# One loop for time mixing and router: mixes folded into doubled projection weights, reciprocal by a seed and a Newton step, numerator formed on TensorE

### What does this kernel compute?

```python
# x: (8, 1024, 256), after the first layer
h = layernorm(x) * (1 + ca) + sa
xx = pad(h, one step)[:, :-1]                       # the token before
xk = h * mix_k + xx * (1 - mix_k)                   # xv, xr likewise
k, v, sr = xk @ Wk.T, xv @ Wv.T, sigmoid(xr @ Wr.T)
ek = exp(k); ekv = ek * v
# over the tokens: out = (eu*ekv + a) / (eu*ek + b);  a = ew*a + ekv;  b = ew*b + ek
x = x + ga * ((sr * out) @ Wo.T)
h = layernorm(x) * (1 + cb) + sb
logits = h @ gate_w.T; probs = softmax(logits)      # top 2 of 8 experts
# an expert whose count is over 1280 contributes nothing; then experts, gated by gb, added to x
```

### What does the change do?

One loop, and work moved between engines.

Time mixing and router become one function with one loop; the first layer stays as it is. Each projection takes two weights, W\*mix on the token and W\*(1-mix) on the token before, summed in PSUM, so the difference on GpSimd and the three mixes on VectorE go. The numerator eu\*ekv + a is formed by two multiplications (a diagonal matrix of eu, and the identity) in PSUM. The reciprocal is two ScalarE activations (Abs_reciprocal_sqrt, Square) and a Newton step on VectorE. The router takes the transposed x itself, with the layer norm folded into the gate matrix and into a scale and a shift of the logits; only its statistics stay per batch. The new x is stored batch by batch.

```diff
-def time_mixing(nc, sem, g, w):
+def time_mixing_and_experts(nc, sem, g, w, wx, out):
...
-                def project(m, x, off, name, before):
+                def project(m, name, before):
                     def half(o):
                         def step(n, b):
...
                             for c in range(2):
-                                for h in range(2):
-                                    last = nc.tensor.matmul(BK[n][2 * o + c][:, :], WT[:, m, h, o * P:(o + 1) * P],
-                                                            x[n][:, h, off + c * 512:off + (c + 1) * 512],
-                                                            start=(h == 0), stop=(h == 1))
+                                for v in range(2):
+                                    for h in range(2):
+                                        last = nc.tensor.matmul(BK[n][2 * o + c][:, :], WM[v][:, m, h, o * P:(o + 1) * P],
+                                                                HT[n][:, h, 1 - v + c * 512:1 - v + (c + 1) * 512],
+                                                                start=(v == h == 0), stop=(v == h == 1))
...
+                def numerator(n, b):
+                    pe.wait_ge(s["tanh_r"], 2 * b + 2)
+                    for o in range(2):
+                        pe.wait_ge(s["scanned_a"], 2 * b + o + 1)
+                        for c in range(2):
+                            bank, cols = BK[n][2 * o + c][:, :], slice(c * 512, (c + 1) * 512)
+                            nc.tensor.matmul(bank, DEU[:, o, :], EKV[n][:, o, cols], start=True, stop=False)
+                            last = nc.tensor.matmul(bank, ident[:], SA_[n][:, o, cols], start=False, stop=True)
+                    last.then_inc(s["numerator"], 1)
...
-                staggered(pe, [(.07, wo_t), (.2, z_t), (.64, k(0)), (.68, k(1)), (.84, v(0)), (.9, v(1))],
-                          [(.04, r(0)), (.06, r(1)), (.8, project_out)])
+                staggered(pe, [(.1, k(0)), (.2, k(1)), (.3, v(0)), (.4, v(1)), (.6, r(0)), (.7, r(1)), (.88, numerator)],
+                          [(.5, project_out), (.8, x_t), (.85, logits)],
+                          [(.9, wo_t), (.95, lambda n, b: z_t(n, b, s))], begun=True)
...
+                def root(n, b):
+                    act.wait_ge(s["denominator"], b + 1)
+                    nc.scalar.activation(REC[n], EK[n][:], ACT.Abs_reciprocal_sqrt).then_inc(s["root"], 1)
+                def seed(n, b):
+                    act.wait_ge(s["root"], b + 1)
+                    nc.scalar.activation(REC[n], REC[n], ACT.Square).then_inc(s["seed"], 1)
...
+                staggered(act, [(.1, exp_k(0)), (.2, exp_k(1)), (.5, tanh_r(0)), (.55, tanh_r(1)), (.7, root), (.75, seed)],
+                          [(.6, x_t_out)],
+                          [(.3, z), (.4, scale_wo), (.8, wo_out), (.9, h)], begun=True)
...
+                staggered(dve, [(.2, exp_kv(0)), (.25, exp_kv(1)), (.5, scan(0, SB_, EK, "scanned_b")),
+                                (.52, scan(1, SB_, EK, "scanned_b")), (.55, with_bonus(SB_, EK, "denominator", "scanned_b")),
+                                (.6, scan(0, SA_, EKV, "scanned_a")), (.65, scan(1, SA_, EKV, "scanned_a"))],
+                          [(.01, gated), (.02, error), (.03, refined), (.04, y), (.4, add_x), (.75, logits_out), (.9, stats2)],
+                          [(.1, lambda n, b: mean(dve, n, b, s, 0))], begun=True)
```

More of the change, by code:

```diff
@@ L762, in beside @@
                 step(1 - slot, b - 1)
-    for _, step in early:
-        step(0, 0)
+    if not begun:
+        for _, step in early:
+            step(0, 0)
     beside(0, 0, first=True)
@@ L1329, in sb @@
             return st.enter_context(nc.sbuf_tensor("t_" + name, shape, dtype))
-        WT = sb("WT", [P, 3, 2, D])
+        S2 = range(2)
+        NTT = B * NT
+        WM = [sb(f"WM{v}", [P, 3, 2, D]) for v in S2]
         WO = sb("WO", [P, 2, D])
         COL = sb("COL", [P, 5, 2])
[L1334 to L1342, removed]
+        OMC = sb("OMC", [P, 3, 2])
         EW, EU = sb("EW", [P, 2]), sb("EU", [P, 2])
-        S2 = range(2)
         WS, WOG = [sb(f"WS{s}", [P, 2, D]) for s in S2], [sb(f"WOG{s}", [P, 2, D]) for s in S2]
         ST, MV = [sb(f"ST{s}", [P, NT, 6]) for s in S2], [sb(f"MV{s}", [P, NT, 2]) for s in S2]
+        ST2, MV2 = [sb(f"ST2{s}", [P, NT, 6]) for s in S2], [sb(f"MV2{s}", [P, NT, 2]) for s in S2]
         RL = [sb(f"RL{s}", [P, 4, NT]) for s in S2]
@@ L1584, in expert_layer @@
-def expert_layer(nc, sem, g, w, out):
-    with ExitStack() as st:
-        def sb(name, shape, dtype=F32):
-            return st.enter_context(nc.sbuf_tensor("e_" + name, shape, dtype))
-        S2 = range(2)
-        NTT = B * NT
-        GN, GW = sb("GN", [NE, D]), sb("GW", [P, 2, NE])
-        ONES, PREF = sb("ONES", [P, P]), sb("PREF", [P, NE])
-        ST, MV = [sb(f"ST{s}", [P, NT, 6]) for s in S2], [sb(f"MV{s}", [P, NT, 2]) for s in S2]
-        RL = [sb(f"RL{s}", [P, 4, NT]) for s in S2]
-        Z = [sb(f"Z{s}", [P, NT, D]) for s in S2]
-        HT = [sb(f"HT{s}", [P, 2, T]) for s in S2]
+        SA_ = [sb(f"SA{s}", [P, 2, T + 1]) for s in S2]
@@ new lines, in time_mixing_and_experts @@
+        SB_ = [sb(f"SB{s}", [P, 2, T + 1]) for s in S2]
+        TH = [Z[s][:].rearrange("p (h i) c -> p h (i c)", h=2) for s in S2]
+        WN = EKV[1][:].rearrange("p h t -> p (h t)")[:, 0:6 * D].rearrange("p (m o c) -> p m o c", m=3, o=2)
+        REC = [SB_[s][:, :, 1:T + 1] for s in S2]
+        DEU = sb("DEU", [P, 2, P])
+        XN = [EKV[s][:].rearrange("p h (i c) -> p (h i) c", c=D) for s in S2]
+        GN, GW = sb("GN", [NE, D]), sb("GW", [P, 2, NE])
+        GSC, GSH, GC = (sb(n, [P, 2, B, NE]) for n in ("GSC", "GSH", "GC"))
@@ L1604, in expert_layer @@
         RED = sb("RED", [P, NTT])
+        RS = [sb(f"RS{n}", [P, NTT]) for n in range(3)]
         CNT, KEEP, ANY = sb("CNT", [P, NE]), sb("KEEP", [P, NE]), sb("ANY", [P, 1])
@@ L1608, in expert_layer @@
         B1, B2 = sb("B1", [P, 2]), sb("B2", [P, D])
-        U, YB, ACC = sb("U", [P, 2, T]), sb("YB", [P, NT, D]), sb("ACC", [P, NT, D])
         GROW = sb("GROW", [P, D])
-        BK = [[st.enter_context(nc.psum_tensor(f"e_BK{s}{n}", [P, 512], F32)) for n in range(4)] for s in S2]
+        HF = HT[0][:, :, 1:T + 1]
+        U, YB, ACC = EK[0], EKV[0][:].rearrange("p h (i c) -> p (h i) c", c=D), Z[1]
+        BK = [[st.enter_context(nc.psum_tensor(f"t_BK{s}{n}", [P, 512], F32)) for n in range(4)] for s in S2]
@@ L1612, in expert_layer @@
         X, ident, MOD = g["X"], g["ident"], g["MOD"]
-        s = {n: sem("e_" + n) for n in ("stored", "constants", "gate_loaded", "gateT", "gateT_out", "free", "mean", "z_low",
-                                        "z", "zT", "h", "logits", "shifted", "exp", "counted", "counts", "flag")}
+        s = {n: sem("t_" + n) for n in (
+            "columns_loaded", "weights_loaded", "wo_loaded", "gate_loaded", "zero", "constants", "omc", "decay", "eu_ew", "half",
+            "weightsT", "weights_mixed", "gateT", "gateT_out", "gate_scaled", "gate_means", "gate_centred",
+            "free", "mean", "z", "wo_scaled", "woT", "woT_out", "zT", "h", "k", "exp_k", "v", "exp_kv", "r", "tanh_r",
+            "scanned_b", "scanned_a", "bonus", "denominator", "numerator", "root", "seed", "gated", "error", "refined", "y",
+            "projected", "x_new", "stored0", "stored1", "xT", "xT_out", "logits", "logits_out", "stats2", "stats2_in", "stats2_mid",
+            "shifted", "exp", "counted", "counts", "flag")}
@@ L1618, in expert_layer @@
         xo = out.rearrange("b (i p) c -> p (b i) c", p=P)
-        def z_t(pe, n, b, sm):
-            pe.wait_ge(sm["z"], b + 1)
-            if sm is s:
-                pe.wait_ge(s["z_low"], b + 1)
-            for h in range(2):
-                for i in range(NT):
-                    last = nc.tensor.transpose(BK[n][2 * h + i // 4][:, (i % 4) * P:(i % 4 + 1) * P],
-                                               Z[n][:, i, h * P:(h + 1) * P], ident[:])
-            last.then_inc(sm["zT"], 1)
@@ L1671, in mean, with z_rows, h_t @@
             link.done()
+        def z_rows(act, n, b, sm):
+            act.wait_ge(sm["mean"], b + 1)
+            if sm is s and not early_batch(b):
+                act.wait_ge(s["gated"], b - 1)
+            for i in range(NT):
+                last = nc.scalar.activation(Z[n][:, i, :], X[:, bass.ds(b * NT + i, 1), :].rearrange("p a c -> p (a c)"),
+                                            ACT.Identity, bias=RL[n][:, 3, i:i + 1], scale=RL[n][:, 1, i:i + 1])
+            last.then_inc(sm["z"], 1)
+        def h_t(act, n, b, sm, shift, scale):
+            act.wait_ge(sm["zT"], b + 1)
+            for h in range(2):
+                for c in range(2):
+                    last = nc.scalar.activation(HT[n][:, h, 1 + c * 512:1 + (c + 1) * 512], BK[n][2 * h + c][:, :], ACT.Identity,
```

(244 more changed lines are left out.)

295 lines of the change are left out of this document (50 added, 245 removed).

### What does the profiler show before the change?

One profiled execution on the slowest core, in us unless ns is written; L12 is line 12 of the kernel. 1 busy time (PEld: TensorE's weight loads), 2 busy tenths in 40 slices (PEclk: granted clock), 3 DMA queues, 4 the chain that ended last, 5 costly groups with the idle time before them and its releaser, 6 DMA issues. The chain is left out here.

```text
span 2436.5 us, 29745 instructions
## 1 busy us (share of the span) xinstructions
PE 1672.2 (69%) x10214; PEld 970.2 (40%) x10214; DVE 1559.1 (64%) x3345; ACT 1295.1 (53%) x1183; POOL 392.9 (16%) x385
## 2 busy tenths in 40 slices
PE   4578888888797979766346676766774666556555
PEld 4323333333333434221245555655652333333355
DVE  2737474747475656521476767667634999999774
ACT  0099999999999999998121122211212222222032
POOL 0123231313131313211111101111010111111000
PEclk9799999999999989998667666666676888777766
DMA  3200000000000000000200000000000000000040
GB/s 123 86 1 1 1 1 2 1 2 1 2 1 2 1 2 1 1 1 1 67 1 1 6 7 7 7 6 1 7 1 18 0 0 0 0 0 0 0 138 1
DMA packets 30740, 30.49 MB, mean 13 GB/s; under 512 B 2516, under 2 KB 29824, under 8 KB 30592
## 3 DMA queue, kind: packets, MB, share of 16 engines
q1 hardware_dynamic: 30592, 28.57, 3.9%
HBM read 20.08 MB, written 8.49 MB: 12 GB/s over the span
## 5 line engine op out<-in xcount | busy, mean ns | idle before, releaser
L375 ACT ACTIVATE a_TP<-SC 128x2048 f32<-128x2048 f32 x288 | 564.9, 1961 | 115.2 <-PE SC L481 115.1
L381 ACT ACTIVATE a_TP<-a_TP 128x2048 f32<-128x2048 f32 x288 | 576.2, 2002 | 0.0
L503 PE MATMUL OB<-a_TP,a_VA 128*17 128x512 f32 (+3 forms) x3072 | 324.9, 520 | 4.2 <-POOL a_TP L350 4.2
L350 POOL TENSOR_SCALAR_AFFINE_SELECT a_TP<-a_TP 128x512 f32<-128x512 f32 x256 | 190.2, 761 | 715.1 <-ACT a_TP L381 715.1
L481 PE MATMUL SC<-a_QT,a_KT 64*128 64x512 f16 (+3 forms) x1536 | 184.7, 342 | 173.1 <-ACT a_TP L375 171.3
L481 PEld LDWEIGHTS SC<-a_QT,a_KT 64*128 64x128 f16 x1536 | 53.3, 96 | 399.4 <-ACT a_TP L375 371.1
L1411 PE MATMUL t_BK<-t_XK,t_WT 128*128 128x512 f32 x128 | 75.6, 756 | 107.5 <-DVE t_XK L1514 107.5
L432 PE MATMUL AUX<-a_WQKV,a_HT 128*128 128x512 f32 x256 | 125.2, 615 | 4.9 <-DVE a_VR L669 3.8
L700 DVE COPY a_OS<-OB 128x512 f32<-128x512 f32 x64 | 44.0, 687 | 124.5 <-PE OB L503 123.6
L967 POOL TENSOR_TENSOR r_H<-r_H,r_ROWS 128x2048 f32<-128x2048 f32 x8 | 36.0, 4504 | 504.8 <-PE r_BK L994 504.8
L503 PEld LDWEIGHTS OB<-a_TP,a_VA 128*17 128x17 f32 x3072 | 62.0, 98 | 137.4 <-issue 106.7
(11 more groups left out here) (291 smaller groups left out, 3417.1 us busy)
## 6 DMA issues: line engine op xcount, KB each, us to landing
X<-in_L_attn_x_dram SPq DMA_DIRECT2D x8, 1024.0 KB, 5.4
out_dram<-X SPq DMA_DIRECT2D x1, 8192.0 KB, 26.2
wmod<-in_L_wmod_dram SPq DMA_DIRECT2D x2, 1536.0 KB, 7.9
r_ROWS<-mod_dram SPq DMA_DIRECT2D x8, 384.0 KB, 6.4
r_N<-in_L_ffn_W_dram SPq DMA_DIRECT2D x2, 640.0 KB
r_NQ<-in_L_ffn_W_qkv_dram SPq DMA_DIRECT2D x1, 768.0 KB
r_N<-in_L_ffn_W_dram SPq DMA_DIRECT2D x1, 682.0 KB
a_Z<-in_L_attn_w_q_dram SPq DMA_DIRECT2D x1, 256.0 KB, 2.8
```

The lines of the kernel that those rows point to most:

```text
L350: last_mask = nc.gpsimd.affine_select(out=t, in_=t, compare_op=ALU.is_ge, fill=0.0, base=0, pattern=[[0, 4], [1, P]], channel_multiplier=-1)
L375: nc.scalar.activation(TP[:, u % NTP], SC[:], ACT.Tanh, scale=1.0 / (50.0 * DK ** 0.5 * SPLIT_SCALE ** 2)).then_inc(s_th, 1)
L381: nc.scalar.activation(t, t, ACT.Exp, scale=50.0).then_inc(s_ex, 1)
L503: last = nc.tensor.matmul(OB[m % 2][32 * j:32 * j + DK + 1, to:to + n], VA[:, i, 4 * q + j, :], TP[:, u % NTP, j, at:at + n], start=(i == ...
```

### How long did it take before?

| what | value |
|---|---|
| time, median of 3 runs | 2439.1 us |
| the profiled execution: its own time, its span | 2438.72 us, 2436.5 us |
| busy in the span: PE, DVE, ACT, POOL | 1672.2, 1559.1, 1295.1, 392.9 us |
| first layer, up to the loads of the second layer's weights | 0 to 1840 us |
| those loads and the weights' transposition | 1840 to 1852 us |
| time mixing, eight batches | 1852 to 2321 us |
| router, eight batches and the ranking | 2321 to 2436.5 us |
| router: logits of batches 0 and 1 copied out at | 2347.40, 2357.55 us |
| 2100 to 2150 us, busy: PE, DVE, ACT, POOL | 31.32, 47.06, 11.22, 6.21 us |
| VectorE, one 128x1024 reciprocal, 16 of them | 6540 ns |

### Did it help?

The edit cost 2.6% of the run time.

The changed kernel takes 2502.07 us (median of four, 2500.76 to 2503.49) against 2437.97 us (four runs of the kernel before): a ratio of 1.0265, 95% interval 1.0247 to 1.0283. It is 64 us slower; the profiled execution spans 2499.0 us.

What follows compares the result with a forecast made beforehand. TensorE was to set the pace at 73 us a batch instead of 55: eight batches +144 us, the router's pass -97, rsqrt and scaling 2 more, net +49, giving 2488 us, range 2450 to 2525.

Steps and rivals of the forecast that it cites:

- VectorE drops to about 37 us a batch and no longer sets the pace: Time-mixing loop: without the mixes and the 6.54 us reciprocals, VectorE, busy 47 of 50 us before, keeps about 37 a batch.
- TensorE's work is 63 to 68 us a batch and sets the pace: Loop: projections, numerator, output projection, transpositions and logits sum to 63 to 68 us of TensorE a batch, setting its pace.
- Doubling the projections costs 21 us a batch, the numerator 7: Loop on TensorE: three projections take about 42 us where they took 21; the numerator adds 16 instructions, 7 us.
- TensorE's waits for copies, the holes, are some 7 us and may cost clock; 73 us a batch: Loop: logits wait for ScalarE's copy, z_t for wo_out, k(0) for h, some 7 us together; a batch takes 73 us.
- The router's pass goes except 18 us of ranking; 2 more for the new rsqrt and scaling: After the loop: of the router's separate 115 us only 18 stay, -97; the new rsqrt and scaling add 2.
- Filling and draining the loop takes 29 us, as before: Loop's start and end: 469 - 440 = 29 us before the change, kept the same after it.
- The other side: Loop: upper clock throughout, holes of 2 or 3 us, 66 us a batch, 2432 us; faster by over 0.2% given 0.08.

### Why the prediction came out

The main cause of the 64 us: the change moved the loop's limit from VectorE to TensorE, and a batch takes 75.1 us on TensorE where VectorE had paced it at 55.0. Of these 20 us, 7.4 are work (TensorE's work for one batch is 62.4 us at the upper clock, measured with no idle time in it), 6.0 are waits that its order leaves, and the other 6.7 are nearly all time lost at the lower clock. Eight batches at +20 us are +160; the separate router pass that went was worth some 86 (94 us of pass, less 7.6 that came back ahead of the ranking), filling and draining the loop takes some 11 us less, and the first layer ended 1.5 us earlier: +62 by the spans.

Taking back either the extra work or the waits turns the sign: with the mixes back on GpSimd and VectorE, and so single weights, the new loop took 2418.2 us; with only its order changed, so that TensorE no longer waits within a batch, 2421.9 us; against 2438.0 before and 2502.1 after. With the numerator alone back on VectorE it took 2459.8 us. So the doubled weights and the numerator on TensorE, in an order with waits, cost more than the rest of the change gave. What the reciprocal on ScalarE gave by itself, and what single weights would give together with the better order, no run shows.

The steps of the prediction, one by one:

- *VectorE drops to about 37 us a batch and no longer sets the pace.* Right: 34.4 us in 75.4.
- *TensorE's work is 63 to 68 us a batch and sets the pace.* Right: 62.4 us, just under the low end. Leaving out the half of the projections on the token before took 20.4 us off a batch and 155 us off the kernel (2347.2 us), about the time of that work at the upper clock (20.8 us); no other engine became the limit.
- *Doubling the projections costs 21 us a batch, the numerator 7.* Right: 20.4, and 6.9 by the run with the numerator back on VectorE.
- *TensorE's waits for copies, the holes, are some 7 us and may cost clock; 73 us a batch.* The step that was mis-sized, by 2 us a batch, 16 in all. The idleness was 6.0 us (2.24 ahead of the router's logits, 0.69 ahead of the next batch's transposition, 3.03 ahead of its k projection), but the lower clock cost some 6.7 more, for which the 73 left little: the logits took 5.4 to 6.7 us where I had 2 to 3.9, the numerator 8.6 to 9.5 for 6.9, the k and v projections up to 30.7 for 27.6. That the batch came so near is partly luck: 73 less 7 left 66 us for the work, 3.6 more than it was.
- *The router's pass goes except 18 us of ranking; 2 more for the new rsqrt and scaling.* Some 9 us too good: the ranking was 21.3 us before and 21.5 after, and the last batch's statistics with the layer norm of all tokens' logits took 7.6.
- *Filling and draining the loop takes 29 us, as before.* Some 11 us too dear: from 12 us after the first load to the last logits there are 619 us, 18 more than eight batches of 75.07. This and the step above nearly cancelled, which is luck, so the batch's 2 us are most of the 14 by which the forecast of 2488 us was short.
- *The other side: the clock stays up, the holes shrink to 2 or 3 us, 2432 us.* This was a real path, only not this kernel's: the same arithmetic, in an order that leaves TensorE no wait within a batch, took 2421.9 us.

Of TensorE's clock (1.00 is its upper level, 0.50 its lower): in the logits behind a 2.24 us hole the granted clock was 0.67 (in another batch 0.52), in the numerator after them 0.70 to 0.80, and in the first 5.8 us of the k projection behind the 3.03 us hole 0.50 in one batch and 1.00 in the next. Once the holes were gone it was 1.00 all through every second batch; in the others it still fell behind the logits (0.62 over 3.08 us), so the holes are not the whole of it. The Trainium skill, "TensorE: Matmul & The Clock Gate", section "HAM oscillation — how this bites in real kernels", says that a loop which waits between bursts of products loses the clock in each turn, and advises an order that keeps TensorE at work. The trace agrees in this: a batch took 75 us with the waits and 63 without, and about half of the difference was not idle time; the page's waits are for DMA, these are for ScalarE's copies.

ScalarE's two activations of the reciprocal come with another table, 1.28 us a load, fifteen of them in the loop; in the changed kernel they ran beside TensorE's work. The Trainium skill, "ScalarE: Activation LUTs", section "What ACT_TABLE_LOAD costs", gives about 1283 ns for the load and about 1380 ns more for a drain. The load is as here; the drain is not seen: a load began as the activation before it ended, and the next activation began 1.30 us after the load's start.

### What carries over to other kernels?

Work moved off the limiting engine has to be summed on the engine that receives it, at its upper clock, and compared with the old pace: here 62 us against 55, before any wait. The pass that was saved would have paid for these 7 us a batch; it did not pay for the waits as well. So look at that engine's order: here three places a batch where it waits for a copy of what it has just made cost 6.0 us of waiting and 6.7 us more, nearly all in clock, and other products of the two batches at work put in between took 11.8 of these 12.7 us away (80 us in all, by order alone). A group that runs at the lower clock may return only its upper-clock time when it is taken out: here the numerator took 8.6 to 9.5 us and gave back 6.9.

### What did the runs show of the hardware that was not expected?

- Short holes within a TensorE stream of 75 us cost clock: behind one of 2.24 us the granted clock averaged 0.52 to 0.67 over the logits and 0.70 to 0.80 over the numerator, some 14 us together; behind one of 3.03 us the k and v projections were slowed in four of six batches (up to 30.7 us for 27.7); behind one of 0.69 us the transposition ran at 1.00. How much of the fall is the hole's doing and how much that of the logits themselves, no run separates.
- The transposition of 16 blocks of 128x128 float32 takes 3.67 us at a granted clock of 0.50 and 1.9 at 1.00, so the 3.65 us of the kernel before (also at 0.50) was the lower level's time and not the operation's price.
- VectorE was slower beside GpSimd's difference: a 128x2048 product took 3.86 us where the same product took 2.29 in the changed kernel, which has no difference on GpSimd, and two mixes 4.10 where the next two, behind the difference, took 2.47.
